# A block of linear attention, softmax attention and a mixture of experts: a batch's period of 71 in place of 88 slots

### Which function is being tuned?

```python
h = _layernorm(x) * (1 + ca) + sa
x = x + ga * attn(h)        # linear attention
h = _layernorm(x) * (1 + cb) + sb
x = x + gb * ffn(h)         # softmax attention, then a mixture of experts

def attn(x):                # 16 heads of 8
    q, k, v = silu(x @ Wq), silu(x @ Wk), x @ Wv
    q, k = rope(q), rope(k)
    energy = einsum('bhnd,bhmd->bhnm', q, k) * tril(ones)
    out = einsum('bhnm,bhmd->bhnd', energy, v) * sigmoid(x @ Wg1 @ Wg2)
    return (layernorm(out) * ln_w + ln_b) @ Wo

def ffn(x):
    x = x + msa(layernorm1(x))          # softmax over 512 keys, 16 heads
    z = layernorm2(x)
    e = argmax(z @ gate_w + gate_b)     # one of 8 experts
    return x + gelu(z @ w1[e]) @ w2[e]  # 128 -> 512 -> 128
```

### Which lines change?

A batch begins 71 slots after the one before it in place of 88. The whole linear attention of a batch (all eight units, all four products, and its output projection) follows on its inputs in one run on banks 6 and 7, where it was split between two passes of the loop and began on banks 0 and 1. The three streams of the following batch may now begin within the pass of this one. The copies of the residuals become transfers on SyncE's queue through two more tiles, and the second bf16 part of queries and keys is made by ScalarE in place of GpSimd. The values, the routing and the second transposes move from bank 4 to bank 5. SyncE's transfers are in another order: the third group's shift rows are sent after the next batch's parts are stored and its first group is loaded.

```diff
-LAG_S2 = 16 + 8
-LAG_PV = 12
+LAG_S2 = 25
+LAG_PV = 10
 EXP_RING = 4
 SHIFT = 18
-Y_AT = LAG_S2 + LAG_PV + 17
-
-
-HEAD = 12
+Y_AT = (56, 71, 98)
+
+
+PERIOD = 71
+HEAD = 64 + LAG_S2 + LAG_PV - PERIOD
 FIRST_HEAD = 28
 
-P_AT, PROJ_AT, LN2_AT, T2_AT, LOGITS_AT, ROUTE_AT, COUNT_AT = 14, 16, 18, 25, 27, 28, 32
-VALUES_AT = 19
-CARRY_AT = 33
-LN_SLOTS = 4
-
-CHUNK_AT, UNIT_AT, ATTEND_AT = (85, 93, 14, 22), (0, 3), (94, 15, 23, 31)
-LN_ATTN_AT, T_ATTN_AT, OUT_AT, X1_AT, LN_X1_AT, LN_H_AT, T_H_AT = 34, 40, 42, 43, 45, 53, 59
-
-KEY_AT = (61, 62)
-
-LN_X_AT, T_X_AT, QKV_AT, GATE_AT, ROPE_AT, T_QK_AT = 58, 65, (67, 68, 69, 70), 72, 74, 80
+P_AT, PROJ_AT, LN2_AT, T2_AT, LOGITS_AT, ROUTE_AT, COUNT_AT = 32, 34, 33, 39, 41, 42, 46
+VALUES_AT = 30
+
+LN_X1_AT, LN_H_AT, T_H_AT, KEY_AT = 29, 38, 44, (47, 48)
+
+LN_X_AT, T_X_AT, QKV_AT, GATE_AT, ROPE_AT, TURN_AT, T_QK_AT = 45, 51, (52, 53, 54, 56), 40, 52, 70, 67
+UNITS_AT, ATTENDS_AT = (71, 73, 75, 77, 79, 81, 82, 85), (76, 82, 83, 87)
+LN_ATTN_AT, T_ATTN_AT, OUT_AT, X1_AT = 89, 96, 98, 112
+NORM_X_AT, NORM_ATTN_AT, NORM_X1_AT, NORM_H_AT, NORM2_AT = 48, 94, 33, 42, 37
+MASK, GATING, TAKING = 1, 1, 1
...
-        def input_bank(row):
-
-            return 2 if is_row(row, 0) or is_row(row, 1) else 0
+        def both(i, following, s):
+
+            return [(row, at) for row, at in ((i, s), (following, s - PERIOD)) if row is not None]
...
+                sp.wait_ge(second_ready, row * 2 + 1)
                 store(slice(3, 5), 0, 1)
+                sp.wait_ge(second_ready, row * 2 + 2)
+                store(slice(1, 5, 3), 1, 1)
+                sp.wait_ge(parts_ready, row * 2 + 1)
                 store(slice(5, 6), 0, 2)
-                sp.wait_ge(parts_ready, row * 4 + 4)
-                store(slice(1, 5, 3), 1, 1)
+                sp.wait_ge(parts_ready, row * 2 + 2)
                 store(slice(2, 3), 1, 2)
...
+            def load_group(g):
+
+                heads = packed.rearrange("a p b n -> a (p b) n")
+                sp.dma_start(k_packed[:, g], heads[0, 2 * g * P:2 * (g + 1) * P, :]
+                             .rearrange("(a p) n -> p a n", p=P)).then_inc(packed_landed[g], 16)
+                for j in range(HJ):
+                    r, at = KR * (j % 2), KR * (HJ * g + j)
+                    sp.dma_start(q_pairs[r:r + KR, g, j, :], heads[1, at:at + KR, :]).then_inc(packed_landed[g], 16)
+
+            def send_shift(i, g):
+
+                sp.wait_ge(shiftT_ready, i * HG + g + 1)
+                for j in range(HJ):
+                    r = KR * (j % 2) + SLICES - 2
+                    sp.dma_start(q_pairs[r:r + SLICES * (PARTS - 1) + 1:SLICES, g, j, :],
+                                 shiftT[PARTS * j:PARTS * (j + 1), g % 2, :]).then_inc(shift_landed[g % 2], 16)
+
+            def put_aside():
+
+                sp.dma_start(h_aside[:, :, :], h[:, :, :]).then_inc(set_aside, 16)
+                sp.dma_start(x1_aside[:, :, :], x1[:, :, :]).then_inc(set_aside, 16)
 
             def softmax_row(i, has_before, has_inputs, has_next):
-                for g in range(HG):
-                    if g == 2 and has_before:
-                        sp.wait_ge(scattered, 16 * NT * i)
-                        load_gb(i)
-                    if g == 2 and has_inputs:
-                        next_x(i + 2)
-                    if g == 3 and has_inputs:
-                        next_mod(i + 2)
-                    sp.wait_ge(shiftT_ready, i * HG + g + 1)
-                    for j in range(HJ):
-                        r = KR * (j % 2) + SLICES - 2
-                        sp.dma_start(q_pairs[r:r + SLICES * (PARTS - 1) + 1:SLICES, g, j, :],
-                                     shiftT[PARTS * j:PARTS * (j + 1), g % 2, :]).then_inc(shift_landed[g % 2], 16)
+                if has_inputs:
+                    next_x(i + 2)
+                send_shift(i, 1)
                 if has_next:
-                    pack(i + 1, i)
+                    sp.wait_ge(h_ready, i + 2)
+                if has_inputs:
+                    load_mod_cols(i + 2)
+                if has_next:
+                    sp.wait_ge(max_mm, i * NQ + 49)
+                if has_inputs:
+                    load_mod(i + 2)
+                if has_next:
+                    store_parts(i + 1)
+                if has_before:
+                    sp.wait_ge(kept, i)
+                sp.dma_start(h_kept[:, :, :], h_aside[:, :, :]).then_inc(kept_landed, 16)
+                sp.dma_start(x1_kept[:, :, :], x1_aside[:, :, :]).then_inc(kept_landed, 16)
+                if has_next:
+                    sp.wait_ge(parts_stored, (i + 1) * 16 * STORES + 16 * STORES)
+                    load_group(0)
+                send_shift(i, 2)
+                if has_next:
+                    sp.wait_ge(kept_landed, 32 * i + 32)
+                    put_aside()
+                    sp.wait_ge(s2_mm, i * NQ + 32)
+                    load_group(1)
+                if has_before:
+                    sp.wait_ge(scattered, 16 * NT * i)
+                    load_gb(i)
+                send_shift(i, 3)
+                if has_next:
+                    sp.wait_ge(s2_mm, i * NQ + 48)
+                    load_group(2)
+                    sp.wait_ge(s2_mm, i * NQ + 64)
+                    load_group(3)
+                    send_shift(i + 1, 0)
...
-                    nc.gpsimd.tensor_tensor(parts[:, part, 1, :], rest[:, part, :],
-                                            const("ones")[:, 0:1].broadcast_to([P, S]), ALU.mult)                        .then_inc(parts_ready, 1)
-                    pool.wait_ge(parts_ready, row * 4 + 2 * part + 1)
...
-                if before is not None:
-                    rsqrt(var2_ready, rstd2_ready, before + 1)
-                if before is not None:
-                    finish(before)
-                if after is not None:
-                    rsqrt(var_ready, rstd_ready, after * LNS + LN_ATTN + 1)
-                if before is not None:
-                    scatter(before)
                 if after is not None:
                     rsqrt(var_ready, rstd_ready, after * LNS + LN_X1 + 1)
                     modulate(after)
+                if before is not None:
+                    rsqrt(var2_ready, rstd2_ready, before + 1, 1)
+                    finish(before)
+                if after is not None:
                     rsqrt(var_ready, rstd_ready, after * LNS + LN_H + 1)
                 if ahead is not None:
                     rsqrt(var_ready, rstd_ready, ahead * LNS + LN_X + 1)
                 if after is not None:
                     split(after)
+                if before is not None:
+                    scatter(before)
                 if ahead is not None:
                     cross(ahead)
                     for c in range(NT):
                         query_blocks(ahead, c)
+                    rsqrt(var_ready, rstd_ready, ahead * LNS + LN_ATTN + 1)
...
+                for part in range(2):
+                    yield KEY_AT[part] + 3
+                    act.wait_ge(rest_ready, row * 2 + part + 1)
+                    nc.scalar.activation(parts[:, part, 1, :], rest[:, part, :], ACT.Identity)\
+                        .then_inc(second_ready, 1)
...
-                nc.scalar.activation(h_kept[:, :, :], h[:, :, :], ACT.Identity).then_inc(carried, 1)
-                yield CARRY_AT + 2
-                nc.scalar.activation(x1_kept[:, :, :], x1[:, :, :], ACT.Identity).then_inc(carried, 1)
...
+                    for row, at in both(i, following, s):
+                        if at % 16 == SHIFT % 16 and SHIFT <= at < SHIFT + 16 * HG:
+                            g = (at - SHIFT) // 16
+                            act.wait_ge(shift_mm, row * HG + g + 1)
...
-                steps = sorted([(CHUNK_AT[c] + UNIT_AT[n], c, n) for c in range(2) for n in range(2)] +
-                               [(ATTEND_AT[0], 0, None)], key=lambda step: step[:2])
-                for at, c, n in steps:
+                for at, c, n in sorted([(UNITS_AT[2 * c + n], c, n) for c in range(NT) for n in range(2)] +
+                                       [(ATTENDS_AT[c], c, 2) for c in range(NT)]):
                     yield at
-                    if n is None:
-                        attend(row, 0, core)
+                    if n == 2:
+                        attend(row, c, core)
                     else:
                         if c == n == 0:
                             pe.wait_ge(kT_ready, row + 1)
                         unit(row, c, n)
...
-            def linear(row, core):
-
-                for c in range(1, NT):
-                    if c >= 2:
-                        yield from chunk(row, c)
-                    yield ATTEND_AT[c]
-                    attend(row, c, core)
...
-            def shift_rows(i, g, has_next):
+            def shift_rows(i, g, has_before, has_after):
 
                 pe.wait_ge(shift_ready, i * HG + g + 1)
-                if g >= 1:
```

(191 more changed lines are left out.)

105 lines of the change are left out of this document (38 added, 67 removed).

### What did one profiled run look like?

The page is one execution under the profiler, slowest core; times in us unless marked ns, Lnnn a source line. Parts: engine busy times, 40 slices in busy tenths (PEclk is TensorE's granted clock), DMA queues, the critical chain, the costliest instruction groups (busy, mean ns, idle before and its releaser), DMA issues.

```text
span 1013.9 us, 18985 instructions
## 1 busy us (share of the span) xinstructions
PE 814.0 (80%) x6050; PEld 378.2 (37%) x6051; DVE 686.4 (68%) x1812; ACT 452.0 (45%) x866; POOL 285.6 (28%) x285
## 2 busy tenths in 40 slices
PE   4625688897889788978998899889988878935996
PEld 1312242343234323332334233423342232225996
DVE  3444887289848984898579857985798388342443
ACT  2002026814581458145814572457235727704663
POOL 2322202412341134113421332133213111022564
PEclk9767899999999999999999999999999999967998
DMA  4104000310131013101310231023101311065441
GB/s 127 59 18 138 8 2 20 114 34 3 62 112 35 1 60 114 31 1 60 104 41 1 60 100 45 1 60 94 52 1 43 96 52 43 2 213 140 128 127 58
DMA packets 60557, 62.38 MB, mean 62 GB/s; under 512 B 8243, under 2 KB 56136, under 8 KB 60512
## 3 DMA queue, kind: packets, MB, share of 16 engines
q1 hardware_dynamic: 56608, 52.60, 17.6%
q0 software_dynamic: 3328, 8.41, 2.3%
q10 hardware_dynamic: 576, 0.79, 0.3%
HBM read 35.96 MB, written 23.84 MB: 59 GB/s over the span
## 4 chain that ended last, share of the span: by engine, by line
PE 32%; DVE 30%; issue 23%; POOL 8%; ACT 5%; DMA 1%; DVEq 1%; POOLq 0%; SPq 0%; ACTq 0%
DVE negmax L1495 13%; PE bank L902 5%; PE bank L1124 5%; PE bank L1108 4%; PE bank L1081 4%; POOL out L715 4%; PE bank L925 3%; DVE norm L1280 3%; DVE scores_m L1302 3%; DVE stats L1259 3%; PE bank L884 2%; ACT exps L821 2%; PE bank L954 1%; PE bank L930 1%; PE bank L1024 1%
## 5 line engine op out<-in xcount | busy, mean ns | idle before, releaser
L821 ACT ACTIVATE exps<-bank 128x512 f32<-128x512 f32 x512 | 295.8, 597 | 222.9 <-PE bank L1108 219.9
L1495 DVE TENSOR_REDUCE negmax<-bank 128x1 f32<-128x512 f32 x512 | 335.7, 683 | 32.0 <-PE bank L1081 30.9
L1081 PE MATMUL bank<-k_packed,q_pairs 128*128 128x512 bf16 x512 | 198.5, 396 | 76.3 <-DVE negmax L1495 68.2
L1108 PE MATMUL bank<-q_pairs,k_packed 128*128 128x512 bf16 x512 | 188.9, 383 | 5.5 <-ACT exps L821 3.8
L599 POOL TENSOR_TENSOR rstd<-vareps,minus_half 128x4 f32<-128x4 f32 x40 | 40.7, 1019 | 488.1 <-DVE vareps L1273 488.1
L1124 PE MATMUL bank<-exps,vones 128*32 128x256 f32 x2048 | 162.5, 390 | 15.0 <-ACT yT L826 15.0
L1081 PEld LDWEIGHTS bank<-k_packed,q_pairs 128*128 128x128 bf16 x512 | 48.0, 97 | 240.4 <-DVE negmax L1495 196.8
L1302 DVE TENSOR_TENSOR scores_m<-bank,table 128x1024 f32<-128x1024 f32 x64 | 78.1, 1222 | 20.4 <-PE bank L902 19.8
L1124 PEld LDWEIGHTS bank<-exps,vones 128*32 128x32 f32 x2048 | 41.5, 108 | 112.2 <-issue 59.0
L1108 PEld LDWEIGHTS bank<-q_pairs,k_packed 128*128 128x128 bf16 x512 | 50.5, 100 | 77.0 <-ACT exps L821 40.4
L902 PE MATMUL bank<-q_blocks,kT 64*128 64x512 f32 x256 | 74.6, 667 | 4.1 <-POOL q_blocks L607 2.0
(11 more groups left out here) (168 smaller groups left out, 1038.9 us busy)
## 6 DMA issues: line engine op xcount, KB each, us to landing
k_packed<-packed_rows SPq DMA_DIRECT2D x32, 256.0 KB, 2.8
q_pairs<-packed_rows SPq DMA_DIRECT2D x128, 64.0 KB, 2.4
q_blocks<-slots SPq DMA_DIRECT2D x40, 192.5 KB, 2.5
packed_rows<-parts SPq DMA_DIRECT2D x24, 256.0 KB, 2.9
packed_rows<-parts SPq DMA_DIRECT2D x8, 384.0 KB, 2.6
packed_rows<-parts SPq DMA_DIRECT2D x24, 128.0 KB, 2.8
x<-in_x SPq DMA_DIRECT2D x8, 256.0 KB, 8.2
rows<-modulation SPq DMA_DIRECT2D x8, 256.0 KB, 8.1
```

The costliest lines, as they stand in the source:

```text
L821: nc.scalar.activation(exps[:, w % EXP_RING, j, :], bank[:, 2 + m % 2, :], ACT.Exp, scale=SCALE)\
L1081: mm(bank[:, a % 2, :], tile(q_pairs[:, g, j], t), k_part(g, j), start=True, stop=True)\
L1108: mm(bank[:, 2 + m % 2, :], tile(k_part(g, j), t), q_pairs[:, g, j], start=True, stop=True).then_inc(s2_mm, 1)
L1495: V.tensor_reduce(negmax[:, g, j, t:t + 1], bank[:, a % 2, :], AX, ALU.max, negate=True)\
```

### How long did it take before?

| | us |
|---|---|
| median of 3 runs (lowest, highest) | 1017.95 (1015.95, 1021.41) |
| profiled execution, its own time | 1016.16 |
| its span | 1013.9 |
| busy in the span: TensorE, VectorE, ScalarE, GpSimd | 814.0, 686.4, 452.0, 285.6 |

### What was expected?

TensorE was taken to bound the steady part: 88.4 us of work plus 6 us of waits and 2 us of queue made a 96.4 us period, 42 us off over seven, with perhaps 1 us worse fill and drain: 977 us, range 952 to 1007.

### What happened to the run time?

The kernel now needs 3.3% less time.

| | before | after |
|---|---|---|
| median, us | 1018.6 (4 runs, 1015.95 to 1021.41) | 985.01 (4 runs, 983.73 to 986.96) |
| ratio | | 0.9671 (95%: 0.964 to 0.9703) |
| profiled execution, its span, us | 1016.16, 1013.9 | 984.69, 982.9 |

What follows compares the result with a forecast made beforehand.

Steps and rivals of the forecast that it cites:

- the sum of the periods: Between first and last batch: seven periods of 96.4 us, each 6.0 us less, together 42 us off.
- 1 us more for fill and drain together: Before the first batch's end and after the last's: about the same time, perhaps 1 us worse.
- Light stretches disappear: Where only one score stream ran: maxima of one batch now run beside the previous batch's shifted scores nearly everywhere; no separate size.
- 8 us above TensorE's work a period, 6 of waits for the maxima and 2 of the queue: Each period: 88.4 us of TensorE work, some 6 us of remaining waits and 2 us for a queue effect, 96.4 us.
- share of 85% for VectorE: Within a period: VectorE at 85%, about 80 us over 71 slots, so with two banks for maxima some waits stay.
- 2 us for the shift rows behind the loads: SyncE's queue: third group's shift rows wait behind the stores and the first group's loads, adding 2 us a period.
- The strongest way to the other side: Queue wait grows to 6 us, VectorE's backlog stalls maxima 10 us: period 104 us, time about 1030 us; slower 0.15.

### Why was the prediction right in its total and wrong in its terms?

**The main cause.** The kernel went from 1018.6 to 985.0 us because two effects of unlike size came together. The new schedule, with 71 slots on banks of its own, takes 46 to 47 us off: with VectorE's loop placed so that it isn't fetched anew in each pass, the old schedule took 1017.4 us and the new one 971.4; with the loop placed so that it is, 1032.3 and 985.0 us. The change also moved VectorE's loop by 52 instructions, from a good place to a bad one, and that gave 13.6 us back (985.0 against 971.4 us with 76 fills ahead of the loop).

**The step that was off: the sum of the periods.** The prediction took 6.0 us off each of the seven intervals between the batches' ends, 42 us in all. They shrank by 37.7 us, but unevenly: by 3.7, 2.9, 1.5, 2.4, 3.0, 11.5 and 12.7 us. The largest part of what the full periods lacked is the code fetch, which stood in no term: without it they are 96.5 to 98.3 us, near the 96.4 of the forecast. The sum came near all the same, since the last two intervals, which hold less work beside the softmax, shrank by twice as much as was forecast. That the two errors nearly cancel is luck. Seven equal periods were the wrong unit.

**Why the last two shrank so much is open.** With 79 slots in place of 71, both with the code in its good place, these two were only 2.9 and 5.3 us longer, and the full periods 2.6 to 6.5 us. So eight of the seventeen slots account for about 8 of the 24 us; the rest came with the new layout and the other nine slots, which no run takes apart.

**1 us more for fill and drain together: too little for the fill.** The first batch ends 7.4 us later (224.5 for 217.1 us), likely since the next one's work stands in the same slots; this is read from the two traces and no run isolates it. The drain was right: from the last batch's end the kernel takes 124.0 us for 124.7. The intervals and the fill together leave the time 8 us above the 977 of the forecast.

**Light stretches disappear: right, and fewer slots alone don't do it.** Before, 25.2 us passed in every full period without the start of a maximum; in the changed kernel the longest such stretch is 6.5 us. In those 25.2 us VectorE had 4.6 us of work in one 12 us and none in another 4. With 86 slots in the old layout, nothing moved, the stretch stayed at 24.7 us and the kernel took 1020.8 us, 0.3% slower. In the new layout 79 slots took 1010.0 us, with a stretch of 17.9 us, and 71 took 971.4, both with the code in its good place. So 38.7 of the 46 us come with the last eight slots, taken off in the new layout. Which part of the layout makes that possible (the banks, the order of the linear attention, the transfers) was not tested apart.

**8 us above TensorE's work a period, 6 of waits for the maxima and 2 of the queue: about right without the fetch.** Over 88.4 us of TensorE's work, full periods of 96.5 to 98.3 us leave 8 to 10 us; with the fetch, in the changed kernel, it is 11 to 12.5. VectorE sets the pace over part of the period: it is busy 11.65 of 12 us where TensorE is busy 7.9. With the maxima taken over half the columns the full periods fell to 94.3 to 94.9 us and the time to 947.5. Whether its sum or the length of each hand-off counts more stays open. The prediction's share of 85% for VectorE was a loose reading: 80 us are 91% of 88.4 and 83% of 96.4.

**2 us for the shift rows behind the loads: the order was right, the size somewhat too large.** From 300 to 700 us TensorE's matmuls waited 1.7 us for shift rows and its weight loads 3.2, some 1.2 us a period together. The four loads of queries and the four sends were issued in 5.3 us and fitted into the slots.

**The strongest way to the other side** was a period of 104 us from a longer queue wait and a backlog of VectorE. It didn't come. Periods of that length came by other causes: 79 slots with the code in the bad place had 104.5 to 106.7 us and took 1024.3 us.

### What carries over to other kernels?

When a change adds or removes instructions ahead of a large loop, look at the instruction queue's packet count on the page (19 and 39 here), and at idle time of an engine at the loop's edge that no engine ends. A move of the code by some fills is a cheap test, and a comparison of two schedules is fair only with the code in like places. Forecast a pipelined loop pass by pass (fill, full periods, drain) and not as so many equal periods. And look at busy time in windows of a few us: 86 and 82% on average were 66% of one engine beside 97% of the other, and the reverse elsewhere. When a resource can take new work only in part of a pass, read the longest stretch without such work: 25.2 us and 6.5 us here.

### What did the runs show of the hardware?

The place of a loop's code changed the time by 13.6, 14.9 and 14.3 us (new schedule, old schedule, new schedule with 79 slots), with the same work and nearly the same count of instructions. Loops that start at instruction 342, 344 and 470 had no 8 KB fetch in their full periods; those at 386 and 394 had five in each. With five, VectorE stood still 2.3 to 2.8 us at each of four edges in a run.

The Trainium skill, "Runtime: NRT & Kernel Launch", section "Instruction fetch mechanics", says that a taken branch whose target isn't in the engine's window forces a fetch before execution goes on. The traces agree: at one edge VectorE's last instruction ends at 525.1 us, the packet starts at 525.5, and VectorE goes on at 527.4. The same section gives refills of 16 KiB, which it counts as 256 instructions; the packets on q14 are of 8192 bytes here, and those of 16384 bytes stand on q8. The measured size is the one that holds for q14 here.

Why some starts are bad was not found. By the section's count 8192 bytes are 128 instructions, an estimate. One reading is that a body of 352 or 353 instructions touches one block of 128 more from some starts than from others, and that this is one too many to stay. It needs borders that do not lie at multiples of 128: counted from there, the bad starts, 2 and 10 past one, touch three blocks, and the good ones, 86 and 88 past one, touch four. The borders were not located.

A hole in TensorE's work can cost more than its length. After 3.4 idle us in 4, the granted clock was 0.50 over the next 4 us, the lower of its two levels, and a matmul of 0.38 us took 0.61 to 0.63. So it is likely that the fallen clock is why VectorE's gap of about 2.4 us cost 3.5 to 3.9 us a period in the old schedule.
